# The output product of a linear-attention layer: two products of 64 by 128 or four of 64 by 64

**Profiler page.** The page is one execution under the profiler, slowest core; times in us unless marked ns, Lnnn a source line. Parts: engine busy times, 40 slices in busy tenths (PEclk is TensorE's granted clock), DMA queues, the critical chain, the costliest instruction groups (busy, mean ns, idle before and its releaser), DMA issues.

```text
span 1613.5 us, 28900 instructions
## 1 busy us (share of the span) xinstructions
PE 1561.8 (97%) x7630; PEld 965.3 (60%) x7630; DVE 1419.3 (88%) x4713; ACT 1417.5 (88%) x2968; POOL 1359.7 (84%) x1620
## 2 busy tenths in 40 slices
PE   1899999999999999999999999999999999999998
PEld 1577777776226777777523777777777777752222
DVE  6689999988898999988899999998888888859998
ACT  2799999999788999999987999999999999977785
POOL 1699999999679999999778999999999999966776
PEclk9899999999999999999999999999999999999999
DMA  8300000000252000000045100000000000001223
GB/s 314 133 1 1 1 1 1 1 1 1 96 217 105 1 1 1 1 1 1 1 175 191 53 1 1 1 1 1 1 1 1 1 1 1 1 1 60 118 111 131
DMA packets 13216, 70.14 MB, mean 43 GB/s; under 512 B 1664, under 2 KB 3072, under 8 KB 6144
## 3 DMA queue, kind: packets, MB, share of 16 engines
q1 hardware_dynamic: 12048, 67.61, 11.1%
q10 hardware_dynamic: 1008, 0.70, 0.1%
HBM read 34.74 MB, written 33.55 MB: 42 GB/s over the span
## 4 chain that ended last, share of the span: by engine, by line
PE 90%; DVE 3%; ACT 3%; POOL 2%; issue 1%; DMA 1%; SPq 0%; DVEq 0%; POOLq 0%; ACTq 0%
PE bank L388 26%; PE bank L331 24%; PE bank L335 13%; PE bank L377 9%; PE bank L378 9%; PE bank L379 9%; DVE rec L1126 1%; ACT normed L649 1%; DVE gn_in L944 1%; DMA xs<-x 1%; DVE halves L991 1%; ACT e_swap L759 0%; ACT kk L670 0%; POOL rstd L842 0%; ACT u L679 0%
## 5 line engine op out<-in xcount | busy, mean ns | idle before, releaser
L814 POOL TENSOR_TENSOR kk<-kk 128x512 f32<-128x512 f32 x512 | 532.3, 1040 | 54.6 <-ACT kk L670 54.2
L388 PE MATMUL bank<-kk,value_t 128*128 128x512 f32 x1024 | 522.5, 593 | 0.0
L670 ACT ACTIVATE kk<-bank,bias_kr 128x512 f32<-128x512 f32 x512 | 337.2, 682 | 6.4 <-PE bank L379 6.4
L377 PE MATMUL bank<-z_hi,wkr_hi 128*128 128x512 f32 x640 | 325.6, 509 | 0.7 <-DVE z_lo L1023 0.5
L378 PE MATMUL bank<-z_hi,wkr_lo 128*128 128x512 f32 x640 | 252.9, 395 | 0.0
L379 PE MATMUL bank<-z_lo,wkr_hi 128*128 128x512 f32 x640 | 252.2, 394 | 0.0
L1126 DVE RECIPROCAL rec<-bank 128x512 f32<-128x512 f32 x64 | 214.8, 3356 | 20.4 <-PE bank L331 20.0
L842 POOL TENSOR_TENSOR rstd<-moment,minus_half 128x8 f32<-128x8 f32 x124 | 203.0, 1637 | 22.7 <-DVE moment L1002 22.2
L649 ACT ACTIVATE normed<-t,shift,rstd 128x128 f32<-128x128 f32 x512 | 211.8, 504 | 2.6 <-POOL shift L857 2.5
L1080 DVE SCALAR_TENSOR_TENSOR bank<-th,bank 128x512 f32<-128x512 f32 x128 | 89.1, 696 | 125.3 <-PE bank L388 125.3
L335 PEld LDWEIGHTS bank<-cst,normed 128*128 128x128 f32 x1024 | 127.9, 141 | 90.7 <-issue 68.0
(11 more groups left out here) (103 smaller groups left out, 3141.6 us busy)
## 6 DMA issues: line engine op xcount, KB each, us to landing
out<-xs SPq DMA_DIRECT2D x30, 1024.0 KB, 3.9
xs<-x SPq DMA_DIRECT2D x24, 1024.0 KB, 4.8
xs<-x SPq DMA_DIRECT2D x15, 512.0 KB, 11.8
out<-xs SPq DMA_DIRECT2D x2, 512.0 KB, 2.7
out<-xs SPq DMA_DIRECT2D x4, 256.0 KB, 2.8
xs<-x SPq DMA_DIRECT2D x2, 256.0 KB, 9.1
key_t<-w_key_t ACTq DMA_DIRECT2D x1, 256.0 KB, 8.1
value_t<-w_value_t SPq DMA_DIRECT2D x1, 256.0 KB, 11.1
```

The costliest lines, as they stand in the source:

```text
L377: mm(dst, wkr_hi[:, w], z_hi[:, :], start=True, stop=False)
L388: mm(bank[5][:, :], value_t[:, piece(j)], kk[:, j * TILE:(j + 1) * TILE], start=(j == 0), stop=(j == HJ - 1)).then_inc(v_done, 1)
L670: f(kk[:, j * TILE:(j + 1) * TILE], bank[3 + j % 2][:, :], ACT.Relu, bias=bias_kr[:, j:j + 1]).then_inc(relu_ready, 1)
L814: tt(k, k, k, ALU.mult).then_inc(k_ready, 1)
```

**Old kernel.**

| | before |
|---|---|
| median of 3 runs | 1615.1 us (1614.09 to 1615.25) |
| the profiled execution: its own time, its span | 1615.27 us, 1613.5 us |
| PE (TensorE matmul) busy | 1561.8 us (97%), 7630 instructions |
| PEld (weight loads) busy | 965.3 us (60%), 7630 instructions |
| DVE (VectorE) busy | 1419.3 us (88%) |
| ACT (ScalarE) busy | 1417.5 us (88%) |
| POOL (GpSimd) busy | 1359.7 us (84%) |
| chain that ended last | PE 90%, DVE 3%, ACT 3%, POOL 2%; PE line 331 24% |
| reciprocal (L1126), 64 times | 214.8 us busy, 3356 ns each, 20.4 us idle before |
| granted TensorE clock, mean | 0.996 |

**Task.**

```python
def _L1_conv_ref(x, Wq, Wk, Wv, B, Wm):
    xf = x.reshape(bs, c, h * w)
    q = jnp.einsum('jc,bct->bjt', Wq, xf)
    k = jnp.einsum('jc,bct->bjt', Wk, xf)
    v = jnp.einsum('jc,bct->bjt', Wv, xf)
    ek = jnp.exp(k)
    eB = jnp.exp(B)
    num = jnp.einsum('ji,bit->bjt', eB, ek * v)
    den = jnp.einsum('ji,bit->bjt', eB, ek)
    out = q * (num / den)
    out = jnp.einsum('oj,bjt->bot', Wm, out)
    return out.reshape(bs, c, h, w)

x = x + _L1_conv_ref(_gn(x), ...)     # _gn: group norm over 32 groups
```

**Patch.** Each product of 64x128 weights is made as two of 64x64 weights, one for each half of the output channels. All go through the same `one`, and the semaphore is raised by the second of each tile.

```diff
                         half = slice(h * IC, (h + 1) * IC)
-                        one(banks[h][:, :], wm_t[half, :], (e_swap if p == pairs - 1 else o)[half, :]).then_inc(ob_done, 1)
+                        for to in (slice(0, IC), slice(IC, C)):
+                            last = one(banks[h][to, :], wm_t[half, to], (e_swap if p == pairs - 1 else o)[half, :])
+                        last.then_inc(ob_done, 1)
```

**Forecast.** The prediction took TensorE to bound the time where the change acts, at 4.81 us a pair. A gain of 0.07 us in each of 64 pairs made 4.5 us, giving 1610.6 us, range 1605.0 to 1617.5.

**Outcome.** Run time stayed within half a per cent, down by 0.38%.

| | before | after |
|---|---|---|
| median | 1614.89 us (6 runs, 1614.09 to 1615.54) | 1608.71 us (6 runs, 1607.74 to 1609.78) |
| ratio to before | | 0.9962, 95% interval 0.995 to 0.9975 |
| span of the profiled execution | 1613.5 us | 1606.9 us |
| PE busy | 1561.8 us, 7630 instructions | 1554.3 us, 7886 instructions |
| PEld busy | 965.3 us | 975.4 us |

The kernel is 6.2 us faster (the spans of the two profiled executions differ by 6.6 us), with 256 matmul instructions more. The first place to look is the group of the reciprocals on the page of the changed kernel: line, engine, operation, shapes, count | busy us, mean ns | idle before, releaser.

A forecast was written before the change was run, and what follows sets the result against it.

The forecast's parts named there:

- TensorE bounds layer 1: Where the change acts, the chain of waits runs 112.18 us through TensorE's products; one pair takes 4.81 us.
- VectorE has idle time to give: Ahead of each reciprocal VectorE idles 0.28 us, so TensorE's gain was claimed to reach the end.
- Streaming doesn't shrink: In the output product, two passes of 0.48 us before and two after, so no gain there.
- The seam to go: From numerator's second pass to output's first: 0.54 us against 0.48 between passes of one shape; 0.06 to 0.1 us a pair goes.
- the sum: Over all pairs of the three stages: 0.07 us each over 64 pairs, 4.5 us in all.
- All 64 pairs gain alike: The other two stages were taken to be like the one read, each of 64 pairs gaining 0.07 us.
- Twice as many instructions, with both halves reading the same rows: In the output, eight loads and matmuls start staggered: 0.1 us more a pair, 1621.5 us; slower by over 0.2% given 0.16.

**Why the prediction was right in its cause and missed the size of its terms.**

The main cause of the measured outcome (1614.89 to 1608.71 us) is that TensorE changes the shape of its products one time less for each pair of tiles. The output product, as four of 64x64, follows the numerator's 64x64 products without a change: from the last pass of the one to the first of the other it took 0.54 us before and 0.43 after, and the pair went from 4.81 to 4.67 us. One change less is worth about 0.16 us, and the narrower weights another 0.04; some 0.07 us of that were lost again to the next bound, told below. The runs bear it out: with the queries issued between the numerator and the output, so that the neighbours differ in shape either way, the kernel took 1623.63 us with 64x128 and 1622.22 us with 64x64 output products; 1.4 us were left of the 6.2, and the pair took 4.96 and 4.92 us. The Trainium skill states the rule in "TensorEngine Tiling (Array Packing)", section Key Properties: changing the tiling mode, and not just the tile, drains TensorE. By that rule one drain less is the greater part of the gain, and the traces agree, at about 0.16 us for each change of shape.

Point by point:

- **TensorE bounds layer 1, and VectorE has idle time to give.** Right. The idle time ahead of the reciprocals fell from 20.4 to 13.8 us, as much as the span fell.
- **Streaming doesn't shrink, since two passes for the output stay two.** Right: output to projections was 1.06 us and is 1.04. With one tile as a 64x128 product and the other as two of 64x64, the two tiles no longer ran side by side, a pair took 5.80 us and the kernel 1673.98 us. So in these runs products ran side by side only in one shape, which both the old and the new output product keep within themselves.
- **The seam to go is 0.06 us, perhaps up to 0.1.** This is the step that failed. The prediction compared the 0.54 us ahead of the output with 0.48 us, the distance from first to second pass of the 64x64 products, and took that for a bare pass. But it is itself the first pass behind a change of shape; a bare pass is 0.43 us. So a change of shape costs 0.11 us ahead of the new shape and 0.05 us in its first pass, 0.16 us in all. With 0.04 us for the narrower weights and 0.07 us lost again, the pair gained 0.13 us (4.81 to 4.67 by the rounded rows) instead of the 0.07 of the sum.
- **All 64 pairs gain alike.** This missed the other way, and the two misses partly cancelled (4.5 us forecast, 6.2 measured). From first to last reciprocal the three stages shrank by 1.80, 1.71 and 2.98 us, 6.49 us in all; at 0.135 us each that is 48 pairs' worth. At the start of the stages for images 0 and 1 the chain of waits runs through ScalarE and GpSimd, and the first seven distances between reciprocals in the last stage add up to 35.5 us in both kernels; the last reciprocals of a stage were 4.62 us apart before as after.
- **Twice as many instructions, with both halves reading the same rows, could overlap badly, for 1621.5 us.** It cost nothing by itself: between two projections, in the kernels with the queries issued first, the eight instructions took 1.02 us up to the next product and the four 1.06. A staggered start did come in the changed kernel (1.04 us up to the next product where 0.97 were possible), but it was handed on from the numerator, whose products started 0.08 us late in the pair read.
- **The next bound wasn't in the sum.** VectorE's reciprocal (3.36 us), the denominator product that waits for its bank (1.1 us) and the hand-overs make 4.62 us, and many pairs are now 4.62 us apart. From the 4.81 us before, only 0.19 were to be had. With the output product cut to 64 of its 512 pixels, 0.75 us less work for TensorE by its passes, every steady pair took 4.62 us, 0.05 less than the 4.67 of the full change. The bound bites before it is reached: by its rows TensorE's pair would take 4.60 us in the changed kernel, but the numerator never starts sooner than 0.27 us behind the end of a reciprocal, the denominator now comes 0.15 to 0.25 us behind it in the steady pairs (0.32 before), and the lateness of the numerator passes through the output to the projections. That is the 0.07 us between 4.60 and 4.67.

**What to carry to other kernels.**

Count, along TensorE's order of work, how often the shape of the weights (rows by columns in use) changes between neighbours, and price each change with two distances, each less that of two passes deep inside a run of one shape: the one across the change and the first one behind it (0.11 and 0.05 us here). Never take as a bare pass one that follows a change. Splitting a product so that it has its neighbour's shape can pay though it doubles the instructions, while two shapes inside what ran side by side cost 1.0 us a pair here. Before counting on the whole gain, add up the next loop (here reciprocal and denominator in one bank, 4.62 us): it caps what TensorE can pass on, and near the cap its hand-overs already take a part.

**What the runs showed of the hardware.**

- A change of shape costs about 0.16 us with float32 passes of 512 columns at a granted clock of 0.996 to 0.999, be it from 64x64 to 64x128, to 128x64, or back; five kernels with three or four changes a pair lie at 0.16 or 0.17 us for each, and the changed kernel, with two, at 0.19 with its late numerator and at 0.15 without.
- Products of two tiles in different rows of the array run side by side when both are 64x128 (1.06 us for both tiles), but not when one tile's is 64x128 and the other's are 64x64: 1.05 and 1.01 us, one behind the other.
- The numerator's products never start sooner than 0.27 us behind the end of the reciprocal before it, in the traces of all seven kernels; where the denominator starts 0.15 us behind that end, the numerator follows it 0.12 us later. What takes this time was not tried.
- Between the same neighbours, 64x64 weights make the output 0.04 us shorter than 64x128 (1.02 against 1.06 us). A weight load takes 0.184 us with 128 columns and 0.133 us with 64 in the traces, which is nearly as much and would be open just behind a change of shape, where no load slips in ahead; that this is the reason was not tried. The Trainium skill, "TensorE: Matmul & The Clock Gate", section LDWEIGHTS, has a load's time go with its columns; the two durations agree with that in direction.
